# Weighing each expert's output instead of its activations in the last layer of an audio tower

### Which function is being tuned?

```python
scores = softmax(x @ gate_w.T)                     # 320 tokens, 8 experts
topk_ids, topk_w = grouped_topk(scores)            # 2 of 8, from the best 2 of 4 groups, weights summing to 1
combine = zeros((T, 8)).at[arange(T)[:, None], topk_ids].add(topk_w)
gu = einsum('th,eih->tei', x, w13_weight)          # hidden 256, inner 512, each for gate and up
gate, up = gu[..., :512], gu[..., 512:]
act = silu(gate) * up
act = act * combine[:, :, None]
out = einsum('tei,ehi->th', act, w2_weight)
h = h + out                                        # x above is layernorm(h)
```

### What was edited?

Before, a share multiplies the gate's SiLU, 32 times on GpSimd. After it, the down products of the four pieces of one expert accumulate by themselves; ScalarE copies both halves of the expert's output from PSUM, and GpSimd multiplies them by the share and adds them to the residual, for the first seven experts. VectorE does both for the last one, straight from PSUM. The shares are spread at three places, four, two and two, in other banks, and their copies stand between the first pieces' work. Two operations move in VectorE's order (the low weight parts 2 and 3), the copy of the high part of `combine` moves ahead of the first SiLU, and the idle matmuls grow by 4 ahead of the row spread and by 5 behind it.

```diff
--- before.py
+++ after.py
@@ -36,12 +36,12 @@
 W1_COLS = 2 * 2 * F1 + (F1 // P) * D
 PIECE = W1_COLS // (F1 // P)
 GATE_UP = ((1, 2), (3, 4), (5, 0))
-SHARE_BANK = (6, 7, 5, 0)
+SHARE_BANK = (5, 0, 6, 7, 6, 7, 6, 7)
 FIRST, REST = slice(0, 4 * SLOT), slice(4 * SLOT, E0 * SLOT)
 RING = 8
 
 WARM = dict(taps=9, gelu1=7, gelu2=4, rope=13, centred=5, softmax0=30, softmax1=18, resid1=3, centred1=5, onehot=8, place=2,
-            x_slot=2, resid2=3, centred2=5, resid3=3, centred3=5, x_low=6)
+            x_slot=2, resid2=3, centred2=5, resid3=3, centred3=5, root3=4, x_low=11)
 
 
 CB1, CB2, CB3, CB4, CB5, CNW, CFR, CTIME, NVEC = 0, 1, 2, 4, 6, 8, 10, 11, 11 + T
@@ -186,7 +186,7 @@
 
         share = carve(arena, 0, E1, N)
         gate_out = [carve(arena, 2560 + i * N, N) for i in range(NG)]
-        gate_share = [carve(arena, 3520 + i * N, N) for i in range(NG)]
+        expert_out = carve(arena, 3520, 2, N)
         act_in = [carve(arena, 4480 + i * N, N) for i in range(NG)]
         final_tok = carve(arena[0:B, :], 5440, T, P, 2)
 
@@ -202,8 +202,9 @@
         lane_rstd_mm = [sem(f"lane_rstd_mm{l}") for l in range(2)]
         lane_rstd_ready = [sem(f"lane_rstd_ready{l}") for l in range(2)]
         factor_ready = [sem(f"factor_ready{l}") for l in range(2)]
-        hi_ready, lo_ready, xfull_ready, xhi_ready, xlo_ready, acthi_ready, actlo_ready, gshare_ready = (
-            sem(n) for n in ("hi_ready", "lo_ready", "xfull_ready", "xhi_ready", "xlo_ready", "acthi_ready", "actlo_ready", "gshare_ready"))
+        hi_ready, lo_ready, xfull_ready, xhi_ready, xlo_ready, acthi_ready, actlo_ready, expert_ready, weighed_ready, added_ready = (
+            sem(n) for n in ("hi_ready", "lo_ready", "xfull_ready", "xhi_ready", "xlo_ready", "acthi_ready", "actlo_ready",
+                         "expert_ready", "weighed_ready", "added_ready"))
         combt_mm, comb_hi_ready, comb_lo_ready = sem("combt_mm"), sem("comb_hi_ready"), sem("comb_lo_ready")
         pads_set, iotas, lane_ready, slot_ids = sem("pads_set"), sem("iotas"), sem("lane_ready"), sem("slot_ids")
         prob_hi_ready, prob_lo_ready = ([sem(f"prob_{part}_ready{l}") for l in range(2)] for part in ("hi", "lo"))
@@ -360,13 +361,13 @@
                    allow_small_or_imprecise_dtypes=True).then_inc(slot_ids, 1)
             attention(1, 8)
 
-            for n in range(4 * E1):
-                if n % 4 == 0:
-                    pool.wait_ge(share_ready[n // 4 % 2], n // 8 + 1)
-                pool.wait_ge(silu_ready, n + 1)
-                if n >= NG:
-                    pool.wait_ge(act_ready, n - NG + 1)
-                g.tensor_tensor(gate_share[n % NG], gate_out[n % NG], share[:, n // 4, :], ALU.mult).then_inc(gshare_ready, 1)
+            for e in range(E1 - 1):
+                pool.wait_ge(share_ready[e % 2], e // 2 + 1)
+                for r in range(2):
+                    pool.wait_ge(expert_ready, 2 * e + r + 1)
+                    g.tensor_tensor(expert_out[:, r, :], expert_out[:, r, :], share[:, e, :], ALU.mult).then_inc(weighed_ready, 1)
+                    pool.wait_ge(weighed_ready, 2 * e + r + 1)
+                    g.tensor_tensor(resid_v[:, r, 0:N], resid_v[:, r, 0:N], expert_out[:, r, :], ALU.add).then_inc(added_ready, 1)
 
 
         @block.scalar
@@ -511,7 +512,7 @@
             def silu(n):
                 act.wait_ge(gate_mm, n + 1)
                 if n >= NG:
-                    act.wait_ge(gshare_ready, n - NG + 1)
+                    act.wait_ge(act_ready, n - NG + 1)
                 s.activation(gate_out[n % NG], bank[GATE_UP[n % 3][0]][:, 0:N], ACT.Silu).then_inc(silu_ready, 1)
 
             def high_act(n):
@@ -520,18 +521,43 @@
                 if n >= NG:
                     act.wait_ge(down_mm, n - NG + 1)
                 s.activation(act_hi[:, n % NG * N:(n % NG + 1) * N], act_in[n % NG], ACT.Copy).then_inc(acthi_ready, 1)
-            silu(0)
+
+            def expert_done(e):
+
+                act.wait_ge(down_mm, 4 * e + 4)
+                if e >= 1:
+                    act.wait_ge(added_ready, 2 * e)
+                for r in range(2):
+                    s.activation(expert_out[:, r, :], bank[6 + r][:, 0:N], ACT.Copy).then_inc(expert_ready, 1)
+
+            def share_out(e):
+
+                act.wait_ge(share_mm, e + 1)
+                s.activation(share[:, e, :], bank[SHARE_BANK[e]][:, 0:N], ACT.Copy).then_inc(share_ready[0], 1)
             act.wait_ge(combt_mm, 1)
             s.activation(prob_hi[0:E1, 0:N], bank[7][0:E1, 0:N], ACT.Copy).then_inc(comb_hi_ready, 1)
-            for e in range(0, E1, 2):
-                act.wait_ge(share_mm, e + 1)
-                s.activation(share[:, e, :], bank[SHARE_BANK[e % 4]][:, 0:N], ACT.Copy).then_inc(share_ready[0], 1)
-            for n in range(4 * E1):
+            silu(0)
+            high_act(0)
+            silu(1)
+            share_out(0)
+            share_out(2)
+            high_part(AHEAD)
+            high_act(1)
+            silu(2)
+            share_out(4)
+            high_part(AHEAD + 1)
+            high_act(2)
+            silu(3)
+            share_out(6)
+            high_part(AHEAD + 2)
+            for n in range(3, 4 * E1):
                 if n + 1 < 4 * E1:
                     silu(n + 1)
                 if n + AHEAD < 4 * E1:
                     high_part(n + AHEAD)
                 high_act(n)
+                if n % 4 == 0:
+                    expert_done(n // 4 - 1)
             for t in (3, 4):
                 act.wait_ge(final_mm, t + 1)
                 s.activation(*to_clips(t), ACT.Copy).then_inc(tok_act_ready, 1)
@@ -809,7 +835,6 @@
                 v.tensor_tensor(x_lo[:, r * N:(r + 1) * N], normed_v[:, r, 0:N], x_hi[:, r * N:(r + 1) * N].bitcast(f32), ALU.subtract)\
                     .then_inc(xlo_ready, 1)
 
-            low_part(2)
             v.tensor_scalar(gscore, ghit_a, BIG, -BIG, ALU.mult, ALU.add)
             then(v.scalar_tensor_tensor(out=masked, in0=hit_a, scalar=-BIG, in1=lsub, op0=ALU.mult, op1=ALU.add))
             mp = masked.rearrange("p k (g j) -> p k g j", j=2)
@@ -827,10 +852,18 @@
             dve.wait_ge(comb_hi_ready, 1)
             v.tensor_tensor(prob_lo[0:E1, 0:N], bank[7][0:E1, 0:N], prob_hi[0:E1, 0:N].bitcast(f32), ALU.subtract).then_inc(comb_lo_ready, 1)
 
-            low_part(3)
-            for e in range(1, E1, 2):
+
+            def share_out(e):
+
                 dve.wait_ge(share_mm, e + 1)
-                v.tensor_copy(share[:, e, :], bank[SHARE_BANK[e % 4]][:, 0:N]).then_inc(share_ready[1], 1)
+                v.tensor_copy(share[:, e, :], bank[SHARE_BANK[e]][:, 0:N]).then_inc(share_ready[1], 1)
+
+            def gated(n):
+
+                dve.wait_ge(silu_ready, n + 1)
+                if n >= NG:
+                    dve.wait_ge(actlo_ready, n - NG + 1)
+                v.tensor_tensor(act_in[n % NG], bank[GATE_UP[n % 3][1]][:, 0:N], gate_out[n % NG], ALU.mult).then_inc(act_ready, 1)
 
             def low_act(n):
 
@@ -838,17 +871,31 @@
                 part = slice(n % NG * N, (n % NG + 1) * N)
                 v.tensor_tensor(act_lo[:, part], act_in[n % NG], act_hi[:, part].bitcast(f32), ALU.subtract).then_inc(actlo_ready, 1)
 
-            for n in range(4 * E1):
-                dve.wait_ge(gshare_ready, n + 1)
-                if n >= NG:
-                    dve.wait_ge(actlo_ready, n - NG + 1)
-                v.tensor_tensor(act_in[n % NG], bank[GATE_UP[n % 3][1]][:, 0:N], gate_share[n % NG], ALU.mult).then_inc(act_ready, 1)
+            low_part(2)
+            gated(0)
+            low_act(0)
+            low_part(3)
+            share_out(1)
+            share_out(3)
+            gated(1)
+            low_act(1)
+            low_part(4)
+            share_out(5)
+            gated(2)
+            low_act(2)
+            low_part(5)
+            share_out(7)
+            for n in range(3, 4 * E1):
+                gated(n)
                 low_act(n)
-                if 1 <= n <= 4 * E1 - AHEAD:
+                if n <= 4 * E1 - AHEAD:
                     low_part(n + AHEAD - 1)
             dve.wait_ge(down_mm, 4 * E1)
+            dve.wait_ge(share_ready[1], E1 // 2)
+            dve.wait_ge(added_ready, 2 * (E1 - 1))
             for r in range(2):
-                v.tensor_tensor(normed_v[:, r, 0:N], bank[6 + r][:, 0:N], resid_v[:, r, 0:N], ALU.add).then_inc(final_ready, 1)
+                then(v.tensor_tensor(normed_v[:, r, 0:N], bank[6 + r][:, 0:N], share[:, E1 - 1, :], ALU.mult))
+                v.tensor_tensor(normed_v[:, r, 0:N], normed_v[:, r, 0:N], resid_v[:, r, 0:N], ALU.add).then_inc(final_ready, 1)
             for t in range(3):
                 dve.wait_ge(final_mm, t + 1)
                 v.tensor_copy(*to_clips(t)).then_inc(tok_ready, 1)
@@ -1213,6 +1260,7 @@
             pe.wait_ge(centred_ready, 4)
             logits(1, E1, carve(w_gates, 2 * E0, 2, E1))
             sums(3)
+            keep_warm(WARM["root3"], 3)
```

(36 more changed lines are left out.)

### What did one profiled run look like?

The page is one execution under the profiler, slowest core; times in us unless marked ns, Lnnn a source line. Parts: engine busy times, 40 slices in busy tenths (PEclk is TensorE's granted clock), DMA queues, the critical chain, the costliest instruction groups (busy, mean ns, idle before and its releaser), DMA issues.

```text
span 280.7 us, 4899 instructions
## 1 busy us (share of the span) xinstructions
PE 260.7 (93%) x1981; PEld 194.6 (69%) x1981; DVE 137.5 (49%) x311; ACT 108.8 (39%) x218; POOL 48.7 (17%) x69
## 2 busy tenths in 40 slices
PE   6999999998899899999899879899999999999982
PEld 2586775645567355465566466579999999999972
DVE  5203116688963413110125555764666666676662
ACT  4324422631004621202034832544655655655530
POOL 4000024003700000000003030012332333333320
PEclk9999979999999999999999989597999999999998
DMA  6999999560409177799997000024052460000002
GB/s 187 419 417 424 417 422 420 193 253 0 144 16 382 62 287 313 285 409 406 423 428 298 2 0 4 0 54 170 2 224 60 169 224 2 1 0 2 0 2 47
DMA packets 7866, 53.11 MB, mean 189 GB/s; under 512 B 1149, under 2 KB 1277, under 8 KB 2852
## 3 DMA queue, kind: packets, MB, share of 16 engines
q1 hardware_dynamic: 7764, 52.67, 47.8%
q10 hardware_dynamic: 80, 0.13, 0.2%
HBM read 52.47 MB, written 0.33 MB: 188 GB/s over the span
## 4 chain that ended last, share of the span: by engine, by line
PE 71%; DVE 14%; DMA 6%; ACT 3%; issue 2%; POOL 1%; SPq 1%; DVEq 0%; ACTq 0%
PE bank L860 70%; DMA ring_b<-in_w_exp 4%; DVE arena L690 2%; DVE arena L676 2%; DVE ring_b L676 2%; DMA arena<-in_windows 1%; DVE ring_b L635 1%; SPq L306 1%; POOL arena L354 1%; ACT lane_to L447 1%; DVE arena L647 1%; ACT prob_hi L452 1%; POOL arena L342 1%; DVE arena L649 1%; DVE arena L758 0%
## 5 line engine op out<-in xcount | busy, mean ns | idle before, releaser
L860 PE MATMUL bank<-x_hi,w_hi 128*128 128x320 f32 x128 | 41.1, 321 | 0.7 <-ACT arena L528 0.6
L369 POOL TENSOR_TENSOR arena<-arena 128x320 f32<-128x320 f32 x32 | 28.1, 880 | 77.4 <-ACT arena L515 42.6
L860 PE MATMUL bank<-x_lo,w_hi 128*128 128x320 f32 x128 | 40.5, 317 | 0.0
L860 PE MATMUL bank<-x_hi,w_lo 128*128 128x320 f32 x128 | 40.4, 315 | 0.0
L860 PE MATMUL bank<-mean_w 128*128 128x512 bf16 x128 | 33.6, 409 | 1.0 <-POOL mean_w L326 1.0
L839 DVE TENSOR_TENSOR act_lo<-arena,act_hi 128x320 fp32r<-128x320 f32 x32 | 16.5, 516 | 29.6 <-ACT act_hi L522 29.6
L769 DVE TENSOR_TENSOR w_lo<-ring_a,w_hi 128x768 fp32r<-128x768 f32 x32 | 30.4, 950 | 0.0
L515 ACT ACTIVATE arena<-bank 128x320 f32<-128x320 f32 x32 | 14.0, 439 | 36.0 <-PE bank L860 36.0
L497 ACT ACTIVATE w_hi<-ring_a 128x768 fp32r<-128x768 f32 x32 | 26.5, 838 | 0.0
L860 PEld LDWEIGHTS bank<-x_hi,w_hi 128*128 128x128 f32 x128 | 24.9, 195 | 2.0 <-DVE x_lo L809 1.0
L860 PEld LDWEIGHTS bank<-x_lo,w_hi 128*128 128x128 f32 x128 | 25.0, 196 | 0.0
(11 more groups left out here) (197 smaller groups left out, 446.7 us busy)
## 6 DMA issues: line engine op xcount, KB each, us to landing
ring_a<-in_w_exp SPq DMA_DIRECT2D x14, 1024.0 KB, 15.6
ring_a<-in_w_exp SPq DMA_DIRECT2D x8, 1536.0 KB, 9.8
ring_b<-in_w_exp SPq DMA_DIRECT2D x10, 1024.0 KB, 26.1
extra<-in_w_exp SPq DMA_DIRECT2D x2, 1024.0 KB, 6.5
ring_a<-in_w_exp SPq DMA_DIRECT2D x4, 512.0 KB, 8.7
ring_b<-in_w_exp SPq DMA_DIRECT2D x4, 512.0 KB, 10.3
ring_b<-in_w_conv SPq DMA_DIRECT2D x1, 1920.0 KB, 7.8
w_qkv<-in_w_qkv SPq DMA_DIRECT2D x1, 1536.0 KB, 11.1
```

The costliest lines, as they stand in the source:

```text
L369: g.tensor_tensor(gate_share[n % NG], gate_out[n % NG], share[:, n // 4, :], ALU.mult).then_inc(gshare_ready, 1)
L860: return nc.tensor.matmul(o, w, x, start=start, stop=stop, **kw)
```

### What were the times without the change?

| | before |
|---|---|
| median of 3 runs | 282.45 us (281.87 to 284.53) |
| profiled execution, its own time | 282.45 us |
| profiled execution, span | 280.7 us |
| mean granted TensorE clock | 0.966 |
| TensorE matmuls busy | 260.7 us (93%) |
| VectorE busy | 137.5 us (49%) |
| ScalarE busy | 108.8 us (39%) |
| GpSimd busy | 48.7 us (17%) |
| TensorE's share of the chain that ended last | 71% |

### Faster or slower?

Slower: a run takes 2.1% more time than it did.

The changed kernel takes 290.0 us (median of 4 runs, 287.87 to 292.95), the kernel before 283.49 us on the same chip (median of 4, 281.87 to 284.61). The ratio is 1.021, with a 95% interval of 1.011 to 1.031: slower by about 2%, and the interval leaves open on which side of 2%. Some executions of either kernel run some per cent longer at a lower mean clock; medians here are over all runs, and ratios are over the others alone.

A forecast was written before the change was run, and what follows sets the result against it. TensorE's 18 matmuls a piece were taken to set the pace from 195 to 270 us, unchanged; head plus 1.5, seams plus 0.2 and tail plus 0.5 gave plus 2.2 us, 284.6 us, between 281.5 and 287.0.

The forecast's parts named there:

- the head: Start of the mixture: plus 1.9 us, less 0.4 for the router, so plus 1.5 us.
- the seams between experts: Between experts: ScalarE, busy 5.56 us of 10, barely fits two copies of 0.44 us; plus 0.2 us in all.
- the tail: End of the mixture: minus 0.4 us and plus 0.9 us, so plus 0.5 us.
- the router's earlier result: Head: low weight part leaves the router's chain, shares' source up to 0.9 us forward; 0.4 us counted as gain.
- the table load of 1.28 us: Head: the load, hidden before ahead of the first SiLU, falls behind the copy of the high part.
- the idle of about 2 us: Head, ahead of the third gate_up: TensorE idles an estimated 2 us, where it waited 0.63 us before.
- the start of that gate_up near 190: Head: the third gate_up starts at about 190 us, as before, and again at a low clock.
- the four shares behind it: Head, after the third gate_up starts: four shares still to be spread, 1.2 us.
- a hold of about 0.7 us ahead of the first down product: Head: the last copy of the shares holds the first down product for another 0.7 us.
- the low clock: Head: the third gate_up runs again at a low clock, as before; no added time was given for it.
- its two terms: Tail: GpSimd's 0.86 us leaves the last piece's chain, minus 0.4; two more operations ahead of the last transposes, plus 0.9 us.
- The strongest way to the other side: Head: full clock from the added idle matmuls on removes slow stretch, idle and router's 0.9 us: 280.5 us; over 1% faster, 0.09.

### Why was the prediction wrong?

The change made the kernel slower, 290.0 us against 283.49. Forecast was 284.6 us, 2.2 us more than before, with a range up to 287.0: a small loss was forecast and a larger one came. A loss of over 1% had been given a chance of 0.37, less than the 0.54 of a change within 1%. In what follows the head is the stretch from the first to the fifth gate_up, the steady part the one from there to the last gate matmul, with the seams between experts in it, and the tail what lies behind. By the profiled executions, whose spans are 289.0 and 280.7 us, the cost is 8.3 us, of which 4.25 lie in the steady part, 3.18 in the head, 0.53 in the tail and 0.34 ahead of the first gate_up.

**The step that failed: the seams between experts, plus 0.2 us.** The prediction asked whether ScalarE has room for two more copies, and said that GpSimd has as much to do as before. It does 28 operations in place of 32, but at other times and four in a row. This is the main cause of the outcome, 4.25 us where 0.2 were forecast: the four GpSimd operations behind each expert collide with VectorE's operations that read two operands from SBUF, and each waits until the other is through. A low weight part of 950 ns takes up to 1.63 us, a GpSimd multiply of 880 ns up to 1.66, and TensorE waits for the low part. From the fifth gate_up to the last gate matmul the kernel takes 76.85 us; with GpSimd's operations cut to one column, and all copies and waits in place, it takes 72.60, exactly the 72.60 of the kernel before. So the copies, to which the forecast gave its 0.2 us, cost nothing there. With ScalarE's copies cut to one column instead, TensorE's waits for the low weight parts rose from six to eleven, so the copies and the banks are not the cause.

The kernel before had GpSimd operations in every piece as well, 32 of them, and in its steady part lost nothing by them: its pieces followed each other every 2.64 us. In its profile, around 242 and 271 us:

```profile
241.24 0.48 DVE L845 TENSOR_TENSOR arena<-bank,arena 128x320 f32<-128x320 f32 x1
...
241.61 0.88 POOL L369 TENSOR_TENSOR arena<-arena 128x320 f32<-128x320 f32 x1 [1.81 <-issue]
...
242.60 0.49 DVE L839 TENSOR_TENSOR act_lo<-arena,act_hi 128x320 fp32r<-128x320 f32 x1 [0.88 <-ACT act_hi L522]
...
270.60 0.86 POOL L369 TENSOR_TENSOR arena<-arena 128x320 f32<-128x320 f32 x1 [1.76 <-ACT arena L515]
270.91 0.90 DVE L839 TENSOR_TENSOR act_lo<-arena,act_hi 128x320 fp32r<-128x320 f32 x1 [1.32 <-ACT act_hi L522]
```

GpSimd's multiply runs from 241.61 to 242.49 us. VectorE finishes its multiply out of PSUM at 241.72 and then stands still for 0.88 us, until 242.60, for a result of ScalarE. The means of that profile say the same: 880 ns for GpSimd's multiplies and 950 for VectorE's low weight parts, neither stretched. The next to last piece showed the collision, too: there a low part of an activation took 0.90 us beside GpSimd's multiply, where the last one took 0.49. The prediction let those two run side by side in the tail, to count less gain there, and did not ask what they do to each other, nor what four such operations in a row would do.

The Trainium skill has the rule, in "SBUF — State Buffer", under "Who interferes with whom": a VectorE instruction with two SBUF inputs contends with a GpSimd instruction that reads SBUF, and not with one that only writes it. The runs here agree on both halves: beside a multiply the low part took 1.63 us, beside a memset of 640 columns 0.95 us, and with memsets in place of all 28 operations TensorE waited for no low weight part.

**The head, plus 1.5 us, was read right in most of its parts and came out too small.** It measured 3.18 us, or 3.52 counted from the span's start (the fifth gate_up at 200.36 in place of 196.84). Read right were the router's earlier result (0.79 us sooner), the table load of 1.28 us that falls behind the copy of the high part, the idle of about 2 us (1.83) ahead of the third gate_up, the start of that gate_up near 190 (189.37), the four shares behind it (8 matmuls, 1.2 us at the full clock's 0.147 us each), and a hold of about 0.7 us ahead of the first down product (0.63). Mis-sized was the low clock. It was taken to cost what it cost before, where the slow stretch ended at about 193 us. In the first profile it lasted from 190.03 to 197.0 us, 24 matmuls at 0.267 us in place of 0.147, four of them of the shares, where the kernel before had 11: 13 more at 0.12 us are 1.6 us, for which the sum had nothing. About 0.9 us more had no term either: it is what is left of the 4.27 us that the stretch from the third to the fifth gate_up grew by, and most of it lies where TensorE changes between the experts' matmuls and those of the shares (starts at 191.87, 192.27 and 192.70 us, in place of steps of 0.267). With the old order of the head put back alone, the stretch from the first to the fifth gate_up fell from 19.28 to 15.96 us and the kernel stood 4.8 us over the one before. With eight idle matmuls on 128 rows in the 1.8 us wait it was 16.52 and 16.17 us in two profiles, and the median 2.0 us under that of the changed kernel on the same chip (288.51 against 290.53); from the third to the fifth gate_up alone it took 7.95 us in place of 10.99. How long the clock stays down is not fixed: in a second profile of the changed kernel it came back sooner and the head took 17.86 us, and in two profiles of kernels with the same head but other work behind it, it stayed down longer and the head took 22.3 us. What lowers the clock there is settled only in part: with twelve matmuls on 8 rows in the wait, TensorE did not stand still at all, and the head took 20.91 us.

On the table load, the Trainium skill states in "ScalarE: Activation LUTs", under "What ACT_TABLE_LOAD costs", about 1283 ns for the load and about 1380 ns more for a drain. The trace agrees with the first and shows nothing of the second: the load starts at 184.72, right behind the copy of 184.28, which took 0.43, and the SiLU starts at 186.02, so here the measured switch of 1.30 us is what counts.

**The tail, plus 0.5 us, was right, in its two terms as well.** GpSimd's multiply left the last piece's chain: from the last gate matmul to the last low part of an activation it takes 2.98 us in place of 3.31, 0.33 less where 0.4 was forecast. VectorE's two more operations came in: from there to the end it takes 8.81 us in place of 7.95, 0.86 more where 0.9 was forecast. That is 0.53 in all.

**The strongest way to the other side** supposed that the added idle matmuls would keep the clock at full speed from there on, for 280.5 us. They did so for the first gate_up, which no longer ran at half clock; but the router's result, not that gate_up, sets when the next work can start, so little of it was gained, and the clock fell later on, behind the shares.

### What carries over to other kernels?

Before moving work on GpSimd, look at what VectorE does at that moment, not at GpSimd's total: in these traces an operation that reads SBUF was free only while VectorE idled or read one of its operands from PSUM, and four in a row did not find such gaps. A mean that is stretched in an untouched group (here 950 to 1078 ns) is the sign to look for. And where new waits follow matmuls on few rows, price the stretch behind them at the lower clock, or fill the wait with matmuls on all 128 rows.

### What did the runs show of the hardware?

- VectorE and GpSimd waited for each other's whole operations when both read SBUF and VectorE read two operands there: 0.95 became 1.63 us on VectorE and 0.88 became 1.47 us on GpSimd, and each end lies within 0.2 us of the other's end plus the usual length. VectorE's multiply with one operand in PSUM took 0.49 us beside a GpSimd multiply, against a mean of 0.48. Beside a memset of GpSimd a low weight part took its usual 0.95 us.
- Matmuls on 8 rows did not hold TensorE's clock though TensorE was busy all through: after eight of them for the shares and twelve more it stood at 1.2 GHz until about 200 us (0.50 from 195 to 200), a head of 20.91 us against 16.17 to 16.52 with fillers on 128 rows.
- GpSimd's multiply of a single column still took 558 ns on average, and its addition of one column 192 ns.
